# Two chains of four small VectorE operations per tile made one chain of five operations on two columns

### What is the reference?

```
x_norm  = x * rsqrt(mean(x*x) + 1e-6) * g_in
scale   = 127 / max(max|x_norm|, 1e-5)           # first quantisation
h       = (clip(round(x_norm*scale), -128, 127) / scale) @ w_in_q.T
up, gate = split(h)
y       = silu(gate) * up
y_norm  = y * rsqrt(mean(y*y) + 1e-6) * g_out
scale   = 127 / max(max|y_norm|, 1e-5)           # second quantisation
out     = x + (clip(round(y_norm*scale), -128, 127) / scale) @ w_out_q.T
```

### Which lines change?

The scalars of normalised tile j and of gated tile j-2 are made together, in one chain of five operations on two columns, where quant_x stood; quant_y is gone from behind gated. The chain waits for the inputs of both. The combined chain has one operation more than one of the old ones, since its factor differs by column and so can't be the scalar operand of a fused operation. Consumers wait for the one semaphore `quanted`. The schedule QUANT_AT follows the steps of tile j, with two more entries at the end for the last two gated tiles. Two small memsets are added to the setup.

```diff
+QUANT_AT = PROJ_AT + [PROJ_AT[-1] + 1, PROJ_AT[-1] + 2]
...
+        def of_x(a, i):
+            return a[:, i % FBUF, 0:1]
+
+        def of_y(a, i):
+            return a[:, (i + 2) % FBUF, 1:2]
...
-            def quant_scalars(i, chain, top, norm, a, r, scale, step, unit):
-                c = slice(i % TBUF, i % TBUF + 1)
-                dve.tensor_scalar(a[:, c], top[:, c], norm[:, c], EPS_Q, ALU.mult, ALU.max).then_inc(chain, 1)
-                dve.wait_ge(chain, 4 * i + 1)
-                dve.reciprocal(r[:, c], a[:, c]).then_inc(chain, 1)
-                e = i % step.shape[1]
-                dve.tensor_scalar(step[:, e:e + 1], a[:, c], unit, 1.0 / 127.0, ALU.mult, ALU.mult).then_inc(chain, 1)
-                dve.wait_ge(chain, 4 * i + 2)
-                dve.tensor_scalar(scale[:, c], norm[:, c], r[:, c], 127.0, ALU.mult, ALU.mult).then_inc(chain, 1)
-
-            def quant_x(i):
-                dve.wait_ge(amax_ready, i + 1)
-                dve.wait_ge(norm2, 2 * i + 2)
-                if i >= TBUF:
-                    dve.wait_ge(norm3, 5 * (i - TBUF) + 1)
-                quant_scalars(i, qx, amax, rstd2, ax, rx, sx, fxh, wstep[:, 0:1])
+            def quant(j):
+
+                if j < TILES:
+                    dve.wait_ge(amax_ready, j + 1)
+                    dve.wait_ge(norm2, 2 * j + 2)
+                if j >= 2:
+                    dve.wait_ge(amaxy_ready, j - 1)
+                    dve.wait_ge(norm3, 5 * (j - 2) + 5)
+                k = j % FBUF
+                dve.tensor_tensor(scaled[:, :], tops[:, k, :], norms[:, k, :], ALU.mult).then_inc(quanted, 1)
+                dve.wait_ge(quanted, 5 * j + 1)
+                dve.tensor_scalar(bounded[:, :], scaled[:, :], EPS_Q, None, ALU.max).then_inc(quanted, 1)
+                dve.wait_ge(quanted, 5 * j + 2)
+                dve.reciprocal(inverse[:, :], bounded[:, :]).then_inc(quanted, 1)
+                dve.scalar_tensor_tensor(out=steps[:, k, :], in0=bounded[:, :], scalar=1.0 / 127.0, in1=wstep[:, :],
+                                         op0=ALU.mult, op1=ALU.mult).then_inc(quanted, 1)
+                dve.wait_ge(quanted, 5 * j + 3)
+                dve.scalar_tensor_tensor(out=scales[:, k, :], in0=inverse[:, :], scalar=127.0, in1=norms[:, k, :],
+                                         op0=ALU.mult, op1=ALU.mult).then_inc(quanted, 1)
...
-            def quant_y(i):
-                dve.wait_ge(amaxy_ready, i + 1)
-                dve.wait_ge(norm3, 5 * i + 5)
-                quant_scalars(i, qy, amaxy, kap3, ay, ry, sy, fy, wstep[:, 1:2])
...
                 for i in tile_at(s - 1):
                     add_bias(i)
+                for j in at(QUANT_AT, s - 1):
+                    quant(j)
                 if s == SUM_STEP + 2:
                     round_win()
-                for i in at(PROJ_AT, s - 1):
-                    quant_x(i)
                 for n in at(MAX_AT, 2 * s):
                     row_max(n)
                 for i in at(PROJ_AT, s - 2):
                     gated(i)
-                for i in at(PROJ_AT, s - 3):
-                    quant_y(i)
```

More of the change, by code:

```diff
@@ L234, in build @@
         ve2 = sb("ve2", [128, TBUF])
-        rstd2 = sb("rstd2", [128, TBUF])
         u = sb("u", [128, TBUF, D])
[L237 to L241, removed]
         xr = sb("xr", [128, D])
@@ L260, in build @@
         vpow = sb("vpow", [128, TBUF])
[L261 to L266, removed]
+        tops = sb("tops", [128, FBUF, 2])
+        norms = sb("norms", [128, FBUF, 2])
+        scaled = sb("scaled", [128, 2])
+        bounded = sb("bounded", [128, 2])
+        inverse = sb("inverse", [128, 2])
+        scales = sb("scales", [128, FBUF, 2])
+        steps = sb("steps", [128, FBUF, 2])
         yr = sb("yr", [128, FF])
@@ L334, in build @@
         amax_ready = sem("amax_ready")
-        qx = sem("qx")
+        quanted = sem("quanted")
         xr_ready = sem("xr_ready")
@@ L349, in build @@
         amaxy_ready = sem("amaxy_ready")
-        qy = sem("qy")
         yr_ready = sem("yr_ready")
@@ L355, in build @@
         out_ready = sem("out_ready")
-        SETUP_POOL = 2
+        SETUP_POOL = 4
         ATTN_LOADS = 16 * 6
@@ L816, in tanh_gate @@
                 act.wait_ge(ffin_ready, i + 1)
-                act.wait_ge(qx, 4 * i + 4)
+                act.wait_ge(quanted, 5 * (i + 1))
                 if i >= 2:
                     act.wait_ge(ag_ready, i - 1)
-                act.activation(th[:, i % 2, :], turn[:, bank_of["ffin", i] + 1, :], ACT.Tanh, scale=fxh[:, i % TBUF:i % TBUF + 1])\
+                act.activation(th[:, i % 2, :], turn[:, bank_of["ffin", i] + 1, :], ACT.Tanh, scale=of_x(steps, i))\
                     .then_inc(tanh_ready, 1)
@@ L830, in round_x @@
             def round_x(i):
-                act.wait_ge(qx, 4 * i + 4)
+                act.wait_ge(quanted, 5 * (i + 1))
                 if i >= 1:
                     act.wait_ge(xi_ready, i)
-                act.activation(xr[:, :], u[:, i % TBUF, :], ACT.Copy, scale=sx[:, i % TBUF:i % TBUF + 1],
+                act.activation(xr[:, :], u[:, i % TBUF, :], ACT.Copy, scale=of_x(scales, i),
                                bias=MAGIC).then_inc(xr_ready, 1)
@@ L849, in round_y @@
             def round_y(i):
-                act.wait_ge(qy, 4 * i + 4)
+                act.wait_ge(quanted, 5 * (i + 3))
                 if i >= 1:
                     act.wait_ge(yi_ready, i)
-                act.activation(yr[:, :], yg[:, i % 2, :], ACT.Copy, scale=sy[:, i % TBUF:i % TBUF + 1],
+                act.activation(yr[:, :], yg[:, i % 2, :], ACT.Copy, scale=of_y(scales, i),
                                bias=MAGIC).then_inc(yr_ready, 1)
@@ L1004, in gain_x @@
                 dve.wait_ge(u_ready, i + 1)
-                dve.tensor_reduce(amax[:, i % TBUF:i % TBUF + 1], u[:, i % TBUF, :], AX.X, ALU.max,
+                dve.tensor_reduce(of_x(tops, i), u[:, i % TBUF, :], AX.X, ALU.max,
                                   apply_absolute_value=True).then_inc(amax_ready, 1)
-            def quant_scalars(i, chain, top, norm, a, r, scale, step, unit):
-                c = slice(i % TBUF, i % TBUF + 1)
-                dve.tensor_scalar(a[:, c], top[:, c], norm[:, c], EPS_Q, ALU.mult, ALU.max).then_inc(chain, 1)
-                dve.wait_ge(chain, 4 * i + 1)
-                dve.reciprocal(r[:, c], a[:, c]).then_inc(chain, 1)
-                e = i % step.shape[1]
-                dve.tensor_scalar(step[:, e:e + 1], a[:, c], unit, 1.0 / 127.0, ALU.mult, ALU.mult).then_inc(chain, 1)
-                dve.wait_ge(chain, 4 * i + 2)
-                dve.tensor_scalar(scale[:, c], norm[:, c], r[:, c], 127.0, ALU.mult, ALU.mult).then_inc(chain, 1)
@@ L1036, in max_y @@
                 dve.wait_ge(yg_ready, i + 1)
-                dve.tensor_reduce(amaxy[:, i % TBUF:i % TBUF + 1], yg[:, i % 2, :], AX.X, ALU.max,
+                dve.tensor_reduce(of_y(tops, i), yg[:, i % 2, :], AX.X, ALU.max,
                                   apply_absolute_value=True).then_inc(amaxy_ready, 1)
-            def quant_y(i):
-                dve.wait_ge(amaxy_ready, i + 1)
-                dve.wait_ge(norm3, 5 * i + 5)
-                quant_scalars(i, qy, amaxy, kap3, ay, ry, sy, fy, wstep[:, 1:2])
             def finish(i):
                 dve.wait_ge(ffout_ready, i + 1)
-                dve.wait_ge(qy, 4 * i + 4)
+                dve.wait_ge(quanted, 5 * (i + 3))
                 dve.scalar_tensor_tensor(out=h[:, i % HRING, :], in0=turn[:, bank_of["ffout", i], 0:D],
-                                         scalar=fy[:, i % FBUF:i % FBUF + 1], in1=h[:, i % HRING, :],
+                                         scalar=of_y(steps, i), in1=h[:, i % HRING, :],
                                          op0=ALU.mult, op1=ALU.add).then_inc(out_ready, 1)
@@ L1104, in _ @@
             pool.memset(mhalf[:, :], -0.5).then_inc(setup_pool, 1)
+            pool.memset(tops[:, :, :], 1.0).then_inc(setup_pool, 1)
+            pool.memset(norms[:, :, :], 1.0).then_inc(setup_pool, 1)
             pool.wait_ge(setup_pool, SETUP_POOL)
@@ L1161, in norm_factor @@
                 pool.wait_ge(norm2, 2 * i + 1)
-                pool.tensor_tensor(rstd2[:, c], ve2[:, c], mhalf[:, :], ALU.pow).then_inc(norm2, 1)
+                pool.tensor_tensor(of_x(norms, i), ve2[:, c], mhalf[:, :], ALU.pow).then_inc(norm2, 1)
             def gain_y(i):
@@ L1171, in norm_y @@
                 c = slice(i % TBUF, i % TBUF + 1)
-                pool.wait_ge(qx, 4 * i + 4)
-                pool.tensor_scalar(kap[:, c], fxh[:, c], fxh[:, c], 2.0, ALU.mult, ALU.mult).then_inc(norm3, 1)
+                pool.wait_ge(quanted, 5 * (i + 1))
+                pool.tensor_scalar(kap[:, c], of_x(steps, i), of_x(steps, i), 2.0, ALU.mult, ALU.mult).then_inc(norm3, 1)
                 pool.wait_ge(norm3, 5 * i + 1)
@@ L1181, in norm_y @@
                 pool.wait_ge(norm3, 5 * i + 4)
```

(2 more changed lines are left out.)

### What does the profiler show before the change?

How to read it: one execution, slowest core, us unless ns; L and a number is a source line. 1 busy time by engine, 2 the same in 40 slices (tenths; PEclk the granted TensorE clock), 3 DMA queues, 4 the chain that set the end, 5 groups by cost and what they waited for, 6 DMA issues and landing times.

```text
span 1193.9 us, 37826 instructions
## 1 busy us (share of the span) xinstructions
PE 1135.8 (95%) x12728; PEld 886.6 (74%) x12728; DVE 957.7 (80%) x2335; ACT 962.2 (81%) x1843; POOL 904.4 (76%) x1613
## 2 busy tenths in 40 slices
PE   6788999999999999999999999999999999999888
PEld 6676777777777777777777777777777777776556
DVE  3555788888888888888888888898888888888785
ACT  2345788888888888888888888888888888888785
POOL 4845898888788888878778878888878888786364
PEclk9889999999999999999999999999999999999999
DMA  8524334443434444444434444444443544322110
GB/s 223 152 61 113 104 100 109 130 114 95 121 100 121 116 120 113 117 112 113 123 86 123 122 110 102 114 113 106 115 122 96 130 115 115 91 76 70 41 45 30
DMA packets 205042, 127.61 MB, mean 107 GB/s; under 512 B 58257, under 2 KB 204246, under 8 KB 204758
## 3 DMA queue, kind: packets, MB, share of 16 engines
q1 hardware_dynamic: 202928, 123.63, 39.7%
q10 hardware_dynamic: 1926, 1.58, 0.5%
HBM read 64.92 MB, written 10.64 MB: 63 GB/s over the span
## 4 chain that ended last, share of the span: by engine, by line
PE 83%; ACT 6%; DVE 4%; issue 3%; DMA 2%; POOL 1%; SPq 1%; POOLq 0%; ACTq 0%; DVEq 0%
PE turn L566 16%; PE score L628 14%; PE turn L650 10%; PE turn L679 7%; PE turn L596 7%; PE score L608 7%; ACT prob L789 5%; PE turn L637 5%; PE turn L658 4%; PE turn L697 3%; PE turn L659 2%; DVE nmax L973 2%; PE turn L548 2%; PE turn L576 2%; PE turn L687 2%
## 5 line engine op out<-in xcount | busy, mean ns | idle before, releaser
L973 DVE TENSOR_REDUCE nmax<-score 99x8 f32<-99x1584 f32 x192 | 347.3, 1809 | 143.3 <-PE score L608 143.1
L789 ACT ACTIVATE prob<-score 99x1584 f32<-99x1584 f32 x192 | 286.5, 1492 | 76.8 <-PE score L628 76.1
L566 PE MATMUL turn<-wlin,xp 128*128 128x192 f32 x1188 | 218.6, 336 | 8.9 <-DMA xp<-in_x 8.5
L566 PEld LDWEIGHTS turn<-wlin,xp 128*128 128x128 f32 x1188 | 198.8, 197 | 10.1 <-issue 9.6
L628 PE MATMUL score<-qkT 32*99 32x198 f32 x3072 | 179.9, 348 | 8.2 <-DVE nmax L973 8.1
L1168 POOL TENSOR_TENSOR yg<-early,gout 128x512 f32<-128x512 f32 x99 | 126.2, 1274 | 41.9 <-DVE early L1033 39.3
L628 PEld LDWEIGHTS score<-qkT 32*99 32x99 f32 x3072 | 116.5, 161 | 51.2 <-issue 42.0
L596 PE MATMUL turn<-xT,wqkv 96*128 96x128 f32 x1188 | 153.6, 279 | 0.0
L650 PE MATMUL turn<-prob,vaug 99*32 99x198 f32 x3072 | 151.3, 337 | 0.0
L596 PEld LDWEIGHTS turn<-xT,wqkv 96*128 96x128 f32 x1188 | 140.5, 192 | 8.5 <-issue 8.5
L650 PEld LDWEIGHTS turn<-prob,vaug 99*32 99x32 f32 x3072 | 90.1, 110 | 63.2 <-issue 39.8
(11 more groups left out here) (98 smaller groups left out, 2286.4 us busy)
## 6 DMA issues: line engine op xcount, KB each, us to landing
xp<-in_x SPq DMA_DIRECT2D x63, 588.0 KB, 5.0
qkT<-qkd SPq DMA_DIRECT2D x168, 96.0 KB, 2.3
orec<-rden_kept SPq DMA_DIRECT2D x192, 49.5 KB
out<-h SPq DMA_DIRECT2D x99, 96.0 KB, 1.9
tab<-joined SPq DMA_DIRECT2D x98, 96.0 KB, 2.5
onum<-osb SPq DMA_DIRECT2D x64, 99.0 KB, 2.5
vaug<-vt SPq DMA_DIRECT2D x30, 148.5 KB
onum<-osb SPq DMA_DIRECT2D x64, 49.5 KB, 2.1
```

The costliest lines, as they stand in the source:

```text
L566: last = pe.matmul(turn[:, k, 0:D], xp[:, c, place:place + TILE], wlin[:, c, :], start=(c == 0), stop=(c == KC - 1))
L789: act.activation(prob[:, :, 4 * g:4 * g + 4, :].rearrange("p t r n -> p r t n"), score[0:TT, :, 0:2 * TOKENS].rearrange("p r (t n) -> p r ...
L973: dve.tensor_reduce(nmax[:, b % 2, :, g:HEADS:GROUPS].rearrange("p t r -> p r t"), score[0:TT, :, 0:2 * TOKENS].rearrange("p r (t n) -> p ...
```

### How long did it take before?

| | before |
|---|---|
| time, median of 3 runs | 1190.31 us (1190.08 to 1194.06) |
| time of the profiled execution | 1195.66 us |
| its span | 1193.9 us |
| PE busy | 1135.8 us, 95% |
| DVE busy | 957.7 us, 80% |
| ACT busy | 962.2 us, 81% |
| POOL busy | 904.4 us, 76% |
| 600 to 700 us: busy of 100 us, PE / DVE / ACT / POOL | 98.00 / 85.83 / 86.13 / 80.12 |
| 1150 to 1194 us: busy of 44 us, PE / DVE / ACT / POOL | 34.84 / 30.04 / 27.50 / 22.67 |
| DVE waited for PE before row_max | 143.1 us, 183 times |
| PE waited for row_max before the second pass of scores | 8.1 us, 13 times |
| first and last scalar chain of x (line 1014) | 106.7 and 1174.2 us |
| chain that ended last, share of PE | 83% |

### What happened to the run time?

Run time went up by 0.92%.

| | before | after |
|---|---|---|
| time, median of 4 runs each | 1191.21 us (1190.08 to 1194.06) | 1202.89 us (1199.0 to 1205.45) |
| ratio, with its 95% interval | | 1.0092 [1.0058, 1.0125] |
| span of the profiled execution | 1193.9 us | 1201.7 us |
| DVE busy | 957.7 us | 919.1 us |
| DVE instructions | 2335 | 2048 |

The account below looks back on a forecast made before the run. The prediction took TensorE as the limit in mid-kernel and VectorE with GpSimd as the last-ending path in the drain. It summed 1190.3 + 4 (drain) + 0.5 (start) to 1194.8 us, 0.4% slower, range 1189.5 to 1199.5 us.

Parts of the forecast that it names:

- the drain's term of about 4 us: Drain: some five steps from about 1150 to 1174 us cost about 1.0 us each, partly hidden by waits: about +4 us.
- the gap at the start: Near the start: tile 0's scalars move a step later and may hold ScalarE once for 1 us or so; 0.5 in the sum.
- nothing for the middle: Mid-kernel: the new wait and longer chain, about 0.5 us, fit in 0.92 us of VectorE idle time; no change within 2 us.
- TensorE is the limit in mid-kernel and VectorE's saving is worth nothing there: Mid-kernel: TensorE is busy 98.00 of 100 us between 600 and 700 us; the change relieves VectorE, which is not the limit.
- The joined chain takes about 0.8 us: Each tile: a fifth link makes the chain about 0.8 us, an estimate, against 0.57 us for four one-column operations.
- In the drain VectorE, with GpSimd behind it, is on the path that ends last: Drain: no row maximum gives slack, and VectorE with GpSimd behind it is on the chain that ends last.
- The factor of y comes 1.4 us too late in the drain, and a step costs about 1.0 us net: Drain: gated product starts about 1.4 + 0.2 us later, 0.57 us returns to the residual; net about 1.0 us a step.
- The other side, 1187 us: Mid-kernel: lighter VectorE takes back half of TensorE's 8.1 us of row-maximum waits, drain idle swallows the wait; no separate chance given.

### Why was the prediction wrong?

The main cause of the outcome is one wait. The scalars of normalised tile j, which need nothing of y, were made to wait for GpSimd's factor of gated tile j-2. Added alone to the kernel before, with both old chains in their places, that wait made it 0.82% slower [0.55, 1.10], or 9.8 us; the whole change made it 0.92% slower [0.58, 1.25], or 11 us. In the drain the wait closes a loop of VectorE and GpSimd: with the chains separate again for the last tiles, the drain alone gave back 7.0 us. With that and tile 0's chain back at its old step, 0.14% was left [-0.03, 0.31].

The step that failed is the drain's term of about 4 us, which measured 7.0 us. The two smaller terms were low as well: 0.5 us for the gap at the start and nothing for the middle.

- **TensorE is the limit in mid-kernel and VectorE's saving is worth nothing there.** Right. VectorE did 38.6 us less work and TensorE's busy time stayed 1135.8 us. Its waits for TensorE ahead of the row maxima and the residuals grew from 153.1 to 174.4 us together.
- **The joined chain takes about 0.8 us.** Near: 0.68 us from its start to the gated product in the drain, against 0.57 us for one of the old ones.
- **Nothing from the middle, to within 2 us.** Right in size, but the common step was not the one to look at. There 0.7 to 1.4 us of idle time stand ahead of most row maxima that follow the chain. In the step near 629 us GpSimd had waited 3.10 us for a transfer, the chain waited 1.17 us for the factor where no idle time followed, and 0.75 to 1.4 us stayed lost in each of the four kernels that have the wait. In two steps soon after tile 0 the factor was late too; in the two kernels where tile 0's chain was back at its old step, these cost 1.8 to 1.9 us, and there the factor of y stood on GpSimd behind operations of 2.3 to 2.4 us that mostly take 0.55 us. With both ends separated, what the middle and these steps leave measures 1.7 us, with an interval that includes zero.
- **In the drain VectorE, with GpSimd behind it, is on the path that ends last.** Half right. In the kernel before, the turn of 5.22 us ran through TensorE and the gate on ScalarE, and the next, of 5.44 us, through VectorE and GpSimd.
- **The factor of y comes 1.4 us too late in the drain, and a step costs about 1.0 us net.** The mechanism was right and the size low: the chain waited 1.08 to 1.73 us a step, a turn went from 5.22 to 6.36 us, and five turns in a row lost 1.10 to 1.57 us each, 1.25 us on average.
- **Some five steps, with waits on TensorE and ScalarE hiding a part: about 4 us.** This is where the sum went wrong. The first two waits of the drain, 1.44 and 1.29 us, were hidden but for 0.17 us; in the five turns behind them nothing was, 6.25 us, and the last turn lost 0.54 us more. The prediction read the lateness of the factor off the old trace and took it step by step. In the new one GpSimd goes from the gain of y (1.28 us) through the factor of x to the factor of y without a wait, so all of these lie in one loop with the joined chain and the gated product, and waits on other engines don't shorten a loop that doesn't pass through them. A smaller part, about 0.4 us by an estimate, is one turn in which TensorE, at a mean granted clock of 0.75, took longer than the loop.
- **The gap at the start costs ScalarE 1 us or so, 0.5 us in the sum.** Right place, wrong size. The schedule leaves one step free between tiles 0 and 1, so the chain for tile 2, which now carries tile 0's y, comes a whole step later than the old one. ScalarE waited 3.50 us, the exponentials behind it were late, TensorE idled 1.71 us and then ran at a granted clock of 0.50 from 142.5 to 145.5 us. Giving tile 0 its old place saved 2.3 us, both by the ratios, where it is within the noise, and by the traces; delaying tile 0 alone in the kernel before cost 3.0 us in its trace and 2.1 us in time, with an interval that just includes no difference. In the prediction this wait was not followed past ScalarE to the exponentials and TensorE.
- **The other side, 1187 us, by TensorE's waits for row maxima being halved.** It did not happen: those waits were 8.1 us before and 9.3 us after.

The sum was 4 + 0.5 us where 7.0 + 2.3 + 1.7 us were measured.

The Trainium skill, page "TensorE: Matmul & The Clock Gate", section "Architectural detail: the array is 16× 32×32, not 1× 128×128", says that ScalarE and VectorE are strict FIFO. The trace agrees: in the drain of the changed kernel a gate was ready at 1160.99 us, VectorE stood idle until 1161.49 us at the chain's wait, and the gated product behind the chain started only at 1162.17 us.

### What carries over to other kernels?

Joining two chains of small operations joins their inputs too: both then start when the later input is there, and all that stands behind the earlier one on that engine waits with it. Before joining, follow the later input back and ask whether it depends, perhaps through another engine's program order, on what stands behind the joined chain; if so there is a loop, and its whole length is the new step time wherever no other path is longer. Cost such a change at the ends as well as in the body: here a gap in the schedule and most turns of the drain lacked the slack that the steady state shows, and a loss there is not hidden by an engine that is 95% busy on average.

### What did the runs show of the hardware?

Two columns cost VectorE hardly more than one. A reciprocal took 0.17 us on 128x2 and 0.16 us on 128x1; the other operations of the chains differ in kind, and took 0.14 to 0.17 us on 128x2 in the drain and 0.19 to 0.22 us on 128x1. The joined chain, with one dependent operation more, took 0.68 us to the operation behind it and an old one 0.57 us. So at these widths it is the number of dependent operations that sets such a chain. The Trainium skill, page "VectorE: DVE Perf Modes", section "The TRN2 errata — SBUF-src ops pay a fixed extra latency per instruction", says that VectorE operations which read SBUF run slower than specified by a fixed cost per instruction and not by a constant factor. These rows agree so far as twice the columns take almost the same time.

A short idle time of TensorE can cost more than itself. With one tile's scalars a step late in the kernel before, TensorE stood 1.47 us without matmuls, then the granted clock was 0.50 (1.2 GHz of 2.4) from 139 to 142 us, the same 32 matmuls took 2.66 us in place of 1.55 us, and the trace lost 3.0 us. The Trainium skill's page "TensorE: Matmul & The Clock Gate", section "Part 1: The HAM clock gate", says that the default state is throttled and that activity releases the throttle, and the trace shows both levels. Whether such a fall comes is not the same in each trace of the same code: in the profiled execution of before the clock fell twice between 1090 and 1130 us and once in the drain; in that of before with tile 0's scalars late, the program is the same there and the clock stayed at 1.00. Each fall moved the two traces apart by 1.6 to 1.7 us. Times at one point of two single traces should be compared only over stretches at the same granted clock.
